# Shared expert with its up products ahead, and the final sums on TensorE, in a decoder layer on one core

**Profile.** How to read it: one execution, slowest core, us unless ns; L and a number is a source line. 1 busy time by engine, 2 the same in 40 slices (tenths; PEclk the granted TensorE clock), 3 DMA queues, 4 the chain that set the end, 5 groups by cost and what they waited for, 6 DMA issues and landing times.

```text
span 544.9 us, 13429 instructions
## 1 busy us (share of the span) xinstructions
PE 476.8 (88%) x4213; PEld 359.8 (66%) x4214; DVE 306.7 (56%) x971; ACT 276.4 (51%) x621; POOL 189.9 (35%) x203
## 2 busy tenths in 40 slices
PE   4999999999987899999995898889999999999300
PEld 4575667656745466666652666669999999999300
DVE  2468678767884247699957271024544544454183
ACT  3476677667744588888623442323333322333156
POOL 4241101110100000007667677104555555555360
PEclk9999999999996699999856899999999999999855
DMA  4399920000000001211111223201222222221393
GB/s 126 92 200 167 306 57 1 1 0 2 2 0 21 21 20 42 58 42 60 60 60 54 64 61 83 54 1 50 65 68 67 67 65 63 73 63 58 99 289 100
DMA packets 54186, 37.92 MB, mean 70 GB/s; under 512 B 5488, under 2 KB 49536, under 8 KB 54144
## 3 DMA queue, kind: packets, MB, share of 16 engines
q1 hardware_dynamic: 45136, 26.07, 20.9%
q0 software_dynamic: 4352, 8.99, 4.7%
q10 hardware_dynamic: 4656, 2.29, 1.4%
HBM read 19.37 MB, written 16.40 MB: 66 GB/s over the span
## 4 chain that ended last, share of the span: by engine, by line
PE 82%; ACT 7%; DVE 5%; issue 2%; DMA 2%; ACTq 1%; POOL 0%; SPq 0%; DVEq 0%; POOLq 0%
PE bank L1100 12%; PE bank L1090 12%; PE bank L1047 6%; PE bank L1038 5%; PE bank L787 4%; PE bank L812 4%; PE bank L971 4%; PE bank L951 4%; PE bank L955 3%; PE bank L839 3%; PE bank L788 3%; PE bank L789 3%; PE bank L830 3%; ACT x2T L722 2%; PE bank L921 2%
## 5 line engine op out<-in xcount | busy, mean ns | idle before, releaser
L434 POOL DMA_INDIRECT routed<-zbuf x72 | 75.0, 1041 | 93.5 <-DVE zbuf L1459 88.6
L709 ACT ACTIVATE prob<-bank 128x512 f32<-128x512 f32 x72 | 43.0, 597 | 104.6 <-PE bank L1090 104.6
L1100 PE MATMUL bank<-wdn,prob 128*128 x576 | 79.4, 281 | 0.3 <-issue 0.3
L1090 PE MATMUL bank<-cT,prob 128*128 128x128 f32 x576 | 77.5, 278 | 0.8 <-DVE cT L1446 0.7
L1090 PEld LDWEIGHTS bank<-cT,prob 128*128 128x128 f32 x576 | 69.9, 191 | 2.1 <-DVE prob L1453 0.9
L1100 PEld LDWEIGHTS bank<-wdn,prob 128*128 128x128 f32 x576 | 69.8, 191 | 1.5 <-issue 0.5
L1453 DVE COPY prob<-wup 128x512 f32 x72 | 30.8, 428 | 45.5 <-PE bank L1090 23.1
L465 ACT ACTIVATE zbuf<-bank 128x512 f32<-128x512 f32 x64 | 38.2, 597 | 22.5 <-PE bank L789 20.6
L1459 DVE TENSOR_SCALAR zbuf<-bank,zbuf 128x128 f32<-128x128 f32 x72 | 25.3, 351 | 29.3 <-PE bank L1100 29.0
L409 POOL TENSOR_TENSOR hlw<-hst,lnw 128x512 f32<-128x512 f32 x8 | 10.3, 1284 | 89.9 <-ACT hst L628 89.9
L699 ACT ACTIVATE qblk<-bank 128x512 f32<-128x512 f32 x32 | 18.8, 598 | 38.2 <-PE bank L1038 38.2
(11 more groups left out here) (223 smaller groups left out, 937.8 us busy)
## 6 DMA issues: line engine op xcount, KB each, us to landing
slots<-x2T SPq DMA_DIRECT2D x8, 585.0 KB, 13.5
zbuf<-slots SPq DMA_DIRECT2D x72, 65.0 KB, 1.8
tkr<-in_x SPq DMA_DIRECT2D x8, 256.0 KB, 2.9
wup<-in_L_ffn_routed_up SPq DMA_DIRECT2D x1, 2048.0 KB, 13.9
cs<-in_ctx SPq DMA_DIRECT2D x8, 256.0 KB, 2.7
zbuf<-tkr SPq DMA_DIRECT2D x8, 256.0 KB, 2.7
wup<-routed SPq DMA_DIRECT2D x8, 256.0 KB, 5.3
wdn<-routed SPq DMA_DIRECT2D x8, 256.0 KB, 5.3
```

Source lines behind the costliest of these rows:

```text
L434: pool.indirect_dma_start(routed, bass.IndirectOffsetOnAxis(ap=xr[n][:, :].bitcast(I32)[:, DEST:DEST + 1], axis=0), yr[n % 4][:, :], None) ...
L709: act.activation(hT[:, n % 2, :], bank[2 + n % 2][:, :], ACT.Gelu).then_inc(s["hT_ok"], 1)
L1090: m = mm(bank[2 + n % 2][:, c * P:(c + 1) * P], wst[:, n % 2, c * P:(c + 1) * P], xrT[:, n % 2, :], start=True, stop=True)
L1100: m = mm(bank[6 + n % 2][:, 0:D], hT[:, n % 2, c * P:(c + 1) * P], wdn[:, bass.ds(e * (FC * D) + c * D, D)], start=(c == 0), stop=(c == FC ...
```

**Starting point.**

| | us |
|---|---|
| median of 3 runs | 545.53 (544.39 to 555.37) |
| the profiled execution, its time | 546.7 |
| its span in the trace | 544.9 |
| TensorE busy | 476.8 (88%) |
| VectorE busy | 306.7 (56%) |
| ScalarE busy | 276.4 (51%) |
| GpSimd busy | 189.9 (35%) |
| mean granted TensorE clock | 0.924 |

**Reference program.**

```python
def _expert(x, w_up, w_down):            # 128 -> 512 -> 128
    h = jax.nn.gelu(jnp.einsum('bsh,hf->bsf', x, w_up), approximate=False)
    return jnp.einsum('bsf,fh->bsh', h, w_down)
shared_out = _expert(x, shared_up[0], shared_down[0])
probs = jax.nn.softmax(jnp.einsum('bsh,he->bse', x, router_w), axis=-1)
top_k_prob, top_k_idx = jax.lax.top_k(probs, 2)          # 8 routed experts
...
for e in range(E_ROUTED):
    routed_out = routed_out + gates[..., e:e + 1] * _expert(x, routed_up[e], routed_down[e])
x = _layernorm(x + shared_out + routed_out + x, axis=-1)  # residual twice: inside and outside of the ffn
```

**Patch.** Four things change. At the end of stage B, the up products and Gelus of group 0 go ahead of the last rank counts but one, and those of groups 1 and 2 ahead of the last router products; ScalarE and VectorE take their steps there in the matching order, so that the roots of the last group but one come ahead of its routing. In the shared expert, up products of group g go ahead of the down products of group g-1. In the last stage TensorE sums `base`, `y0` and `y1` by identity products into one PSUM bank for each group (the first two base products stand ahead of stage C, the others behind it); VectorE takes the statistics and normalises every fourth tile from PSUM, ScalarE the other three, and the sync queue issues the stores. And the rows of `routed` are laid out partition by partition (row p x 32 + t in place of t x 128 + p), so that the load of a group takes four adjoining rows for each partition.

```diff
+    FIN_BANK = [4, 5, 0, 1, 2, 3, 6, 7]
+
+    def total(t):
+        g, k = t // GT, t % GT
+        return bank[FIN_BANK[g]][:, k * D:(k + 1) * D]
...
-        def final(g, n, first=False):
-            for y, ld, first_row, summed in ((y0, ld_y0, 0, "presum_ok"), (y1, ld_y1, B * S, "res1_ok")):
-                if not first:
-
-
-                    sp.wait_ge(s[summed], g - NY + 1 + (NG if summed == "res1_ok" else 0))
-                sp.dma_start(y[:, g4(g * GT), :],
-                             routed[bass.ds(g * W + first_row, W), :].rearrange("(t p) d -> p t d", p=P)).then_inc(ld[n], 16)
-        for n in range(NY):
-            final(n, n, True)
-        with sp.Fori(1, NG // NY) as i:
-            for n in range(NY):
-                final(NY * i + n, n)
+        for g in range(NG):
+            r = slice(g * GT, g * GT + GT)
+            if g >= 2:
+                sp.wait_ge(ld_y[g - 2], 32)
+            for k, y in enumerate((y0, y1)):
+                sp.dma_start(y[:, r, :], routed[k * B * S:(k + 1) * B * S, :].rearrange("(p t) d -> p t d", t=NT)[:, r, :])\
+                    .then_inc(ld_y[g], 16)
+        for g in range(NG):
+            r = slice(g * GT, g * GT + GT)
+            sp.wait_ge(s["fina_ok"], g + 1)
+            sp.wait_ge(s["find_ok"], g + 1)
+            sp.dma_start(out_tok[:, r, :], fin[:, r, :]).then_inc(s["st_fin"], 16)
+        sp.wait_ge(s["st_fin"], 16 * NG)
...
-        st(pool.iota(tkr[:, :, :].bitcast(I32)[:, :, DEST], [[P, NT]], base=0, channel_multiplier=1))
+        st(pool.iota(tkr[:, :, :].bitcast(I32)[:, :, DEST], [[1, NT]], base=0, channel_multiplier=NT))
...
-        pool.iota(tk1[:, :, :].bitcast(I32)[:, :, DEST], [[P, NT]], base=B * S, channel_multiplier=1).then_inc(s["iota_ok"], 1)
+        pool.iota(tk1[:, :, :].bitcast(I32)[:, :, DEST], [[1, NT]], base=B * S, channel_multiplier=NT).then_inc(s["iota_ok"], 1)
...
-        def presum(g, n, i):
-            pool.wait_ge(ld_y0[n], 16 * (i + 1))
-            pool.tensor_tensor(y0[:, g4(g * GT), :], y0[:, g4(g * GT), :], tok[:, g4(g * GT), :], ALU.add)\
-                .then_inc(s["presum_ok"], 1)
-        with pool.Fori(0, NG // NY) as i:
-            for n in range(NY):
-                presum(NY * i + n, n, i)
...
                 maxima(g + 1)
             if second:
                 turned_ctx(g + 2)
+            if g == NG - 1:
+                rsqrt_x(g - 1)
             if g >= 3 and g % 2 == 1:
                 probabilities((g - 3) // 2)
             if second:
             group_b(g)
         heads_keep(NG - 1)
         squares(NG - 1)
-        rsqrt_x(NG - 2)
         rsqrt_h(NG - 1)
-        x2_keep(NG - 2)
-        rsqrt_x(NG - 1)
         def shared_gelu(g):
             for c in range(FC):
                 act.wait_ge(s["shu_ps"], FC * g + c + 1)
                 act.activation(shT[g % 2][:, c, :], bank[SH_BANK[c]][:, :], ACT.Gelu).then_inc(s["sh_ok"], 1)
         shared_gelu(0)
+        x2_keep(NG - 2)
+        rsqrt_x(NG - 1)
+        shared_gelu(1)
         x2_keep(NG - 1)
-        shared_gelu(1)
+        shared_gelu(2)
         probabilities(NR - 1)
-        for g in range(2, NG):
+        for g in range(3, NG):
             shared_gelu(g)
...
         act.preload_act_table_set("natural_log_exp_and_others")
-        def last_a(g, n, i, first=False):
-
-            if not (isinstance(g, int) and g == NG - 1):
-                last_rstd(g + 1, (n + 1) % NY)
-            pause(act, s["shift_ok"], g + 1, s["passed_act"])
-            for k in range(GT):
-                t = bass.ds(g * GT + k, 1)
-                m = act.activation(fin[:, t, :], y1[:, t, :], ACT.Identity, scale=rstdf[n][:, k:k + 1],
-                                   bias=shift[n][:, k:k + 1])
-            m.then_inc(s["fin_ok"], 1)
-            act.wait_ge(s["fin_ok"], g + 1)
-            if not first:
-
-                act.wait_ge(st_o[n], 16 * i)
-            act.dma_start(out_tok[:, g4(g * GT), :], fin[:, g4(g * GT), :]).then_inc(st_o[n], 16)
-
-        def last_rstd(g, n):
+        def last_rstd(g):
+            r = slice(g * GT, g * GT + GT)
             act.wait_ge(s["mv2_ok"], GT * g + GT)
-            if not (isinstance(g, int) and g == 0):
-
-                act.wait_ge(s["rstd2_ok"], g)
-            act.activation(lnv[:, :], mvf[n][:, :, 1], ACT.Ln, bias=eps[:, 0:1]).then_inc(s["lnv2_ok"], 1)
+            act.activation(lnf[:, r], mvf[:, r, 1], ACT.Ln, bias=eps[:, 0:1]).then_inc(s["lnv2_ok"], 1)
             act.wait_ge(s["lnv2_ok"], g + 1)
-            act.activation(rstdf[n][:, :], lnv[:, :], ACT.Exp, scale=-0.5).then_inc(s["rstd2_ok"], 1)
-        last_rstd(0, 0)
-        for n in range(NY):
-            last_a(n, n, 0, True)
-        for n in range(NY):
-            last_a(NY + n, n, 1)
-        for n in range(NY):
-            act.wait_ge(st_o[n], 16 * NG // NY)
+            act.activation(rstdf[:, r], lnf[:, r], ACT.Exp, scale=-0.5).then_inc(s["rstd2_ok"], 1)
+
+        def last_act(g):
+            act.wait_ge(s["shift_ok"], g + 1)
+            for t in range(g * GT, g * GT + GT - 1):
+                m = act.activation(fin[:, t, :], total(t), ACT.Identity, scale=rstdf[:, t:t + 1], bias=shift[:, t:t + 1])
+            m.then_inc(s["fina_ok"], 1)
+        last_rstd(0)
+        for g in range(NG):
+            if g + 1 < NG:
+                last_rstd(g + 1)
+            last_act(g)
...
-                pe.wait_ge(s["rk_ok"], g // 2)
+                pe.wait_ge(s["rk_ok"], min(g // 2, NR - 2) if g < NG - 2 else (g + 1) // 2 - 1)
             for k in range(GT):
                 m = pe.transpose(bank[2][:, k * P:(k + 1) * P], tok[:, g * GT + k, :], ident[:, :])
...
             pe.wait_ge(s["hotb_ok"], r + 1)
-            pe.wait_ge(s["lg_ok"], 2 * r + 2)
+            pe.wait_ge(s["lg_ok"], 2 * r + 2 if r != NR - 2 else NG - 1)
...
         pe.wait_ge(s["ld_sh"], 32)
         pe.wait_ge(s["floor_ok"], NG)
-        ranks(NR - 2)
         sh_up_mm(0)
         x2_turn(NG - 2)
         router(NG - 2)
-        x2_turn(NG - 1)
+        ranks(NR - 2)
+        sh_up_mm(1)
         pe.wait_ge(s["hsq_ok"], 2 * NG)
         sh_down_mm(0)
+        x2_turn(NG - 1)
+        sh_up_mm(2)
         router(NG - 1)
-        sh_up_mm(1)
         sh_down_mm(1)
-        sh_up_mm(2)
+        sh_up_mm(3)
         ranks(NR - 1)
         sh_down_mm(2)
-        for g in range(3, NG):
+        for g in range(4, NG):
             sh_up_mm(g)
-            sh_down_mm(g)
+            sh_down_mm(g - 1)
+        sh_down_mm(NG - 1)
         pe.wait_ge(s["base_ok"], NG)
...
             if (not isinstance(t, int)) or (t >= 2 and t - 2 < SLOT_TILES):
                 down(t - 2, n - 2)
+        def base_in(g):
+            if g == 2:
+                pe.wait_ge(s["xrT_ok"], SLOT_TILES)
+            if g == 4:
+                pe.wait_ge(s["hT_ok"], SLOT_TILES)
+            if g == 6:
+                pe.wait_ge(s["y_ok"], SLOT_TILES)
+            mm(bank[FIN_BANK[g]][:, :], ident[:, :], tok[:, g * GT:g * GT + GT, :], start=True, stop=False, skip_group_check=True)
+
+        def sums(g):
+            r = slice(g * GT, g * GT + GT)
+            pe.wait_ge(ld_y[g], 32)
+            mm(bank[FIN_BANK[g]][:, :], ident[:, :], y0[:, r, :], start=False, stop=False, skip_group_check=True)
+            mm(bank[FIN_BANK[g]][:, :], ident[:, :], y1[:, r, :], start=False, stop=True, skip_group_check=True).then_inc(s["tot_ps"], 1)
+
+        base_in(0)
+        base_in(1)
         for t in range(NX):
             step(t, t, 0)
...
+
+        for g in range(2, NG):
+            base_in(g)
+        for g in range(NG):
+            sums(g)
...
                 normaliser(g)
+            if g == NG - 1:
+                x2_out(g - 1)
+                variance(g)
             if chosen:
                 route_choice((g - 3) // 2)
             if placed:
         dve.wait_ge(s["const_p"], N_TABLES)
         for g in range(-1, NG):
             group_b(g)
-        variance(NG - 1)
-        x2_out(NG - 2)
-        rank_out(NR - 2)
+        logits_out(NG - 2)
         residual_b(NG - 1)
         moments_b(NG - 1)
-        logits_out(NG - 2)
+        rank_out(NR - 2)
+        route_slots(NR - 2)
         x2_out(NG - 1)
-        route_slots(NR - 2)
+        base(0)
         logits_out(NG - 1)
         route_logits(NR - 1)
-        base(0)
+        base(1)
         route_choice(NR - 1)
-        base(1)
+        base(2)
         rank_out(NR - 1)
         route_slots(NR - 1)
         slot_table()
-        for g in range(2, NG):
+        for g in range(3, NG):
             base(g)
...
-        def totals(g, n, i):
-            dve.wait_ge(ld_y1[n], 16 * (i + 1))
-            dve.wait_ge(s["presum_ok"], g + 1)
-            yg = y1[:, g4(g * GT), :]
-            tt(yg, yg, y0[:, g4(g * GT), :], ALU.add).then_inc(s["res1_ok"], 1)
-            dve.wait_ge(s["res1_ok"], NG + g + 1)
+        def statistics(g):
+            dve.wait_ge(s["tot_ps"], g + 1)
+            if g >= 1:
```

(41 more changed lines are left out.)

**After the run.** The edit saved 2.6% of the run time.

The kernel after takes 531.1 us (median of 4 runs, 530.82 to 531.98), against 546.11 us before in the same comparison: ratio 0.9738, 95% interval 0.9709 to 0.9768. The profiled execution took 530.91 us, its span is 529.2 us.

What follows compares the result with a forecast made beforehand. It took the alternating up, Gelu, down chain (7.96 us a group) and ScalarE in the last stage (2.58 us a group) as bounds. 545.5 - 9 + 1.7 - 5.5 = 532.7 us; predicted 532.5, range 525 to 541, 8 times in 10.

Steps and rivals of the forecast that it cites:

- the shared part: End of stage B and shared expert: the new order saves 5.5 us ahead of the groups and 3.5 us over them, together 9 us.
- the last stage: Last stage: eight groups save 3.8 us, the shorter start and end some 1.7, together 5.5 us.
- The join of up and down: Shared expert: up ahead of the previous down hides the Gelu, about 7.3 us a group for 7.96, some 3.5 us in all.
- The hole in front: End of stage B: up products of group 0 fill TensorE's wait for the routing, counted as 5.5 us saved.
- roots and table loads: End of stage B: waits for roots, table loads and the later router take back part of the fill; no separate size given.
- Two base products ahead of the routed stage: Ahead of the routed stage: two identity products add twice 3.45/4, 1.7 us.
- the pace of 2.1 us for a group: Last stage: VectorE's statistics, aggregates, shift, fourth tile and gaps take about 2.1 us a group; TensorE needs 1.7 at full clock.
- The clock in the sums: Last stage: base products keep TensorE busy from 509 to about 514, so the sums run mostly at full clock.
- the prediction's way to the slow side: Last stage: clock falls before the sums, eight pairs take 27.6 us instead of 20.6; the kernel ends at about 547 us.

**Why the prediction was right, and which of its terms were off.**

**The main cause.** The kernel is faster because TensorE waits less at the end of stage B and in the shared expert. From the last attention product to the last shared down product its idle time fell from 12.0 to 1.4 us, and the stretch from 77.4 to 65.3 us, 12.1 of the 15.7 us that the span lost. With this part of the change alone the kernel took 0.9783 of the time before (0.9729 to 0.9836), with all of it 0.9738. The prediction put this part first with 9 us and the whole at 532.5 us; 531.1 was measured, inside its range of 525 to 541. Its terms came to a gain of 12.8 us and the spans differ by 15.7: the shared part was put 3.1 us too low and the last stage 0.8 too high, so the errors cancel in part.

**The join of up and down: undersized.** The prediction put the up products of a group ahead of the down products of the group before at 7.3 us a group where it had been 7.96, and at 3.5 us for all. A joined group took 7.01 us. The step that failed was to keep 3.84 us for the down products: that is what they take behind the wait for the Gelu, and back to back they took 3.57. With the join alone in the kernel before, the stretch fell by 5.4 us, from 77.4 to 72.0, and the idle time of TensorE in it from 12.0 to 6.8.

**The hole in front: undersized, and for one half of its reason.** The prediction counted 5.5 us for up products that fill the hole at the end of stage B in which TensorE waited for the routing; the whole new order there was worth 6.7 us, the 12.1 of the shared part less the 5.4 of the join. Filling the hole alone, with the up products of group 0 ahead of the rank counts and all else as before, gained 1.6 us: the Gelus still stood behind the roots of the last group, and TensorE was busy for 2.96 us of the next 8.4. The rest of the gain, about 5 us, came with the Gelus ahead of those roots, the roots of the last group but one ahead of its routing, VectorE's steps in the same order, and the later up products ahead of router products on TensorE. How these share it was not tried apart. The prediction named roots and table loads only as a cost. The table loads became more: up to the first down product of the shared expert (at 300.27 us) the kernel after starts four, at 289.04, 293.34, 298.26 and 299.78 us, where the kernel before had one up to its own first down product (at 301.64 us), each 1.28 us long. None of them stands on the chain that ended last, and TensorE was busy for most of their time. The Trainium skill (ScalarE: Activation LUTs, "What ACT_TABLE_LOAD costs") measured about 1283 ns for a table load, the same for every set; the traces here agree, with 1.28 us for each.

**Two base products ahead of the routed stage: right in kind.** For the cost of two of the identity products of `base` there, 1.7 us were predicted and 1.4 measured as the later start of the routed stage (3.3 us behind the shared expert and not 1.9). With the two products moved behind the routed stage the 1.4 came back.

**The last stage: a little oversized, by the wrong pace.** 5.5 us were predicted, 4.7 measured (35.8 to 31.1 us behind the last routed product; 31.3 with the new last stage alone). The step that failed was the pace of 2.1 us for a group, put down to VectorE. VectorE needs 1.69; the pace came out at 2.06 because each load waits until the one two groups earlier has landed, and the chain that ended last passes through four such loads, 3.75 to 4.13 us each. That the two numbers are so close is chance. About 2.0 of the 4.7 us come from the row layout: with rows by tile again the last stretch was 33.1 us.

**The clock in the sums: expected full, and it was not at first.** TensorE ran its base products until 503.25 us, waited 2.1 us for the first load, and from 506 to 510 the granted clock was 0.58 and 0.56, close to its lower level of 1.2 GHz. The products of the first two groups took longer (1.91 and 1.87 us for records that take 1.02 at 2.4 GHz). With the two early base products moved from ahead of the routed stage into that gap the clock stayed at 1.00, and the last stretch was still only 0.2 us shorter. The gap alone is not shown to be the cause: with the rows of `routed` laid out by tile TensorE waited 2.3 us at the same place, and with the new last stage alone 2.1 us, and the clock stayed at 1.00 in both. So the prediction's way to the slow side, with all the sums at the low clock, came about for two groups only, and cost little there, since loads set the pace.

**What stays open.** With the last stage alone the whole time was above that of the kernel before (1.013), and with the early up products alone too (1.011). In the one execution of each that was traced, stage B ended some 7 us later (292.9 and 293.6 us against 286.3), ahead of the stages that were edited. The kernel with the join alone ended it at 292.9 us with the same instructions up to there, and the kernel before itself took 543.99 to 557.66 us in one comparison and 544.79 to 556.87 in the other. That the edits have no part in the later end is therefore likely, but why all four runs of each took 549 us or more was not settled.

**What to carry to other kernels.**

Where two engines take turns, put the next group's first product ahead of this group's second, and count as saved also what the products behind the wait take longer than back to back: here 0.95 us a group and not 0.67. Filling a hole on the busiest engine pays only if what it feeds is not queued behind older work on the next engine; look at that engine's order before pricing the fill. When a stage is rebuilt, recompute its pace from the loads too (time from one issue to landing, over the groups in flight: here about 4.1 us over two) and not only from the busy time of the engines.

**What the runs showed of the hardware that was not expected.**

The granted clock of TensorE fell while the profile has the engine busy without a break, and at different times in different executions of the same instructions. Windows of TensorE in stage B, first of the kernel before, then of the one with the join alone, whose instructions are the same up to there:

```profile
240.00:250.00 10.00, 10.00 (x135) 1.00 0.14 39
250.00:260.00 10.00, 10.00 (x133) 1.00 0.25 75
260.00:268.00 8.00, 7.80 (x115) 0.99 0.28 85
268.00:284.00 16.00, 15.89 (x110) 0.50 0.18 57
```

```profile
240.00:250.00 10.00, 10.00 (x88) 0.59 0.12 35
250.00:260.00 10.00, 10.00 (x119) 0.84 0.24 74
260.00:268.00 8.00, 8.00 (x66) 0.50 0.08 26
268.00:284.00 16.00, 16.00 (x136) 0.71 0.19 59
```

Both are busy throughout, and the second is 6.6 us behind at the last attention product. The Trainium skill (TensorE: Matmul & The Clock Gate, "What's actually happening") says that the monitor behind the clock runs freely and isn't reset by the kernel, so that the point of a change depends on how the work falls against it; that the same instructions lose the clock at 240 us in one execution and at 268 in another agrees with it. The 6.6 us of this stretch alone outweigh an edit worth 3 us, so such an edit is read from its own stretch.
